# Rows of 258 words instead of 288 in the V operand of an attention kernel

## The edit

`V_ROW`, the length of a row of `v_hi`, is 258 words instead of 288. A row is then 1,032 bytes instead of 1,152. Each buffer still starts at a multiple of 512 bytes (`operand` asks for it), and holds 8 rows. Row n started at 1,152 n bytes of the buffer and now starts at 1,032 n bytes. A buffer takes 8,256 bytes in each partition instead of 9,216. `v_lo`, with rows of 256 words, is as it was.

```diff
     ONES = 2
     LINE = 512
-    V_ROW = D + 32
+    V_ROW = D + ONES
     BLOCK = 32
```

## The program it belongs to

```python
xn = layernorm(x)
q = xn @ wq.T + bq;  k = xn @ wk.T + bk;  v = xn @ wv.T + bv
attn = softmax((q @ k.T) * 256 ** -0.5)
ffn = xn @ W.T + b + xn @ (up_aux @ (lora_up @ (lora_down @ down_aux))).T
out = x + attn @ v + ffn
```

## Where the time went without the edit

| | |
|---|---|
| Time, median of 3 runs | 518.73 us (518.38 to 518.86) |
| The profiled execution's own time | 518.57 us |
| Its span in the trace | 516.8 us |
| Granted TensorE clock, mean | 1.00 |
| Busy: TensorE | 506.3 us (98%) |
| Busy: GpSimd | 373.7 us (72%) |
| Busy: VectorE | 367.4 us (71%) |
| Busy: ScalarE | 276.6 us (54%) |

### One profiled run, no edit

One profiled execution on the slowest core, in us unless ns is written; L12 is line 12 of the kernel. 1 busy time (PEld: TensorE's weight loads), 2 busy tenths in 40 slices (PEclk: granted clock), 3 DMA queues, 4 the chain that ended last, 5 costly groups with the idle time before them and its releaser, 6 DMA issues.

```text
span 516.8 us, 8100 instructions
## 1 busy us (share of the span) xinstructions
PE 506.3 (98%) x2948; PEld 448.6 (87%) x2948; DVE 367.4 (71%) x839; ACT 276.6 (54%) x589; POOL 373.7 (72%) x221
## 2 busy tenths in 40 slices
PE   5999999999999999999999999999999999999997
PEld 4677897989989898898989989898998989899897
DVE  4789866867589584885868767696758748376594
ACT  3746667365744747267381655736474462724450
POOL 2834785986789966999669979699678976671730
PEclk9999999999999999999999999999999999999999
DMA  8020004000040003200050100501002010000001
GB/s 238 39 82 0 1 33 173 1 41 2 26 179 1 41 1 109 96 2 41 1 197 8 42 2 0 204 1 42 0 35 90 1 42 1 41 1 2 41 9 74
DMA packets 8694, 25.04 MB, mean 48 GB/s; under 512 B 1850, under 2 KB 3792, under 8 KB 7760
## 3 DMA queue, kind: packets, MB, share of 16 engines
q1 hardware_dynamic: 7328, 24.38, 13.0%
q10 hardware_dynamic: 1328, 0.16, 0.2%
HBM read 16.15 MB, written 8.39 MB: 47 GB/s over the span
## 4 chain that ended last, share of the span: by engine, by line
PE 94%; DVE 1%; ACT 1%; issue 0%; DVEq 0%
PE o_ps L1078 12%; PE o_ps L1080 12%; PE o_ps L1079 12%; PE g_ps L998 10%; PE g_ps L1000 10%; PE g_ps L999 10%; PE s_ps L998 8%; PE s_ps L999 8%; PE s_ps L1000 8%; PE o_ps L998 1%; PE o_ps L999 1%; PE o_ps L1000 1%; ACT prod L607 1%; PE s_ps L1078 0%; PE s_ps L1080 0%
## 5 line engine op out<-in xcount | busy, mean ns | idle before, releaser
L507 POOL TENSOR_TENSOR p_lo<-s,p_hi 128x1024 fp32r<-128x1024 f32 x60 | 144.3, 2439 | 40.0 <-ACT p_hi L657 40.0
L650 ACT ACTIVATE s<-s,e 128x512 f32<-128x512 f32 x128 | 84.3, 714 | 116.3 <-DVE s L848 116.3
L1078 PE MATMUL o_ps<-v_hi,p_hi 128*128 128x258 f32 x480 | 136.5, 284 | 0.0
L1080 PE MATMUL o_ps<-v_hi,p_lo 128*128 128x258 f32 x480 | 136.0, 283 | 0.0
L1079 PE MATMUL o_ps<-v_lo,p_hi 128*128 128x256 f32 x480 | 135.8, 283 | 0.0
L1079 PEld LDWEIGHTS o_ps<-v_lo,p_hi 128*128 128x128 f32 x480 | 91.5, 191 | 1.6
L1078 PEld LDWEIGHTS o_ps<-v_hi,p_hi 128*128 128x128 f32 x480 | 90.2, 188 | 1.6
L1080 PEld LDWEIGHTS o_ps<-v_hi,p_lo 128*128 128x128 f32 x480 | 91.2, 190 | 0.0
L807 DVE SCALAR_TENSOR_TENSOR tile_max<-s_ps,e,tile_max 128x512 f32<-128x512 f32 x80 | 59.9, 748 | 32.9 <-PE s_ps L1000 30.7
L998 PE MATMUL s_ps<-xt_hi,zt_hi 128*128 128x512 f32 x192 | 75.0, 390 | 0.0
L999 PE MATMUL s_ps<-xt_lo,zt_hi 128*128 128x512 f32 x192 | 74.7, 389 | 0.0
(11 more groups left out here) (157 smaller groups left out, 988.8 us busy)
## 6 DMA issues: line engine op xcount, KB each, us to landing
out<-base SPq DMA_DIRECT2D x15, 512.0 KB, 2.7
x_sb<-in_L_attn_x SPq DMA_DIRECT2D x7, 1024.0 KB, 7.8
x_t<-in_x_t SPq DMA_DIRECT2D x6, 1024.0 KB, 5.8
x_sb<-in_L_attn_x SPq DMA_DIRECT2D x4, 256.0 KB, 6.7
out<-base SPq DMA_DIRECT2D x4, 128.0 KB, 1.9
s<-in_L_attn_wk SPq DMA_DIRECT2D x1, 256.0 KB, 3.1
s<-in_L_attn_wq SPq DMA_DIRECT2D x1, 256.0 KB, 6.2
s<-in_L_attn_wv SPq DMA_DIRECT2D x1, 256.0 KB, 6.9
```

Source lines behind the costliest of these rows:

```text
L507: nc.gpsimd.tensor_tensor(p_pair(g, p_lo_sb, j), s_pair(j), p_pair(g, p_hi_sb, j).bitcast(f32), ALU.subtract).then_inc(p_lo_made, 1)
L650: nc.scalar.activation(s[:, n, :], s[:, n, :], ACT.Exp, bias=e[b % 2][:, n:n + 1]).then_inc(p_made, 1)
L1078: nc.tensor.matmul(o[:, 0:D + ONES], hi, v_hi[i][:, n, 0:D + ONES], start=first, stop=False)
L1080: mm = nc.tensor.matmul(o[:, 0:D + ONES], lo, v_hi[i][:, n, 0:D + ONES], start=False, stop=last)
```

## On the chip

The edit hardly moved the run time (-0.21%).

| | before | after |
|---|---|---|
| Time, median | 518.76 us | 517.63 us |
| Ratio of the times, 95% interval | | 0.9979 (0.9972 to 0.9986) |
| The profiled execution's own time | 518.57 us | 518.32 us |
| Its span | 516.8 us | 516.5 us |
| First matmul with V to the last matmul | 453.97 us | 452.84 us |

The account below looks back on a forecast made before the run. The prediction took TensorE to bound the kernel, with nothing removed and the row shifts costing nothing: the sum was 0, so 518.73 us stays about 518.8 us, range 518.2 to 522.0.

Parts of the forecast that it names:

- the prediction's rate for a column: TensorE's matmuls: (228 - 121) / (512 - 258) = 0.42 ns a column, with about 13 ns of each matmul not columns.
- the change acts on the bound engine: Products of the weights with V on TensorE: 36% of the span, no idle time before them; the wait chain 94% matmuls.
- the sum of 0: Whole kernel: no instruction, column or byte removed, so 518.73 us stays about 518.8; within 0.2% given 0.54.
- the moved rows touch no more blocks of 16 to 128 bytes than aligned ones: Reads of v_hi: 1,032 bytes shifted by at most 56 bytes never touch one more block of 16, 32, 64 or 128.
- the price of the last two columns: Products with v_hi: every column priced at 0.42 ns, the 258 of v_hi taking no more than v_lo's 256 beside them.
- the rows at 128, 256 and 384 bytes past a multiple of 512 keep the pace of the rest: Reads of v_hi before the change: rows at these offsets were claimed to run as fast as the others.
- a start off the multiples of 128 bytes could cost but hardly gain: 896 matmuls from moved rows: eight extra columns each, 3.0 us, giving 521.8 us; slower 0.40, faster 0.06.

## Afterwards

### Why the prediction was wrong

**The cause of the outcome.** The kernel took 517.63 us instead of 518.76 (ratio 0.9979, 0.9972 to 0.9986), because TensorE, which is busy 98% of the span, streams rows of `v_hi` with 258 columns faster when they don't start on multiples of 128 bytes. The 96 products with V of a chunk of 512 queries took 11.463 us instead of 11.574. With the short rows alone and every other tensor in its old place the kernel took 517.58 us, the same gain. With rows of 290 words, longer than before and also off the multiples of 128 bytes, it took 516.38 us, so neither the shorter row nor the saved room is the cause. With rows of 288 words as before and the data of each moved by 8 bytes it took 518.04 us, beside 518.73 for the kernel before.

**It takes the two columns of ones.** In two more kernels the products read 256 columns of `v_hi` instead of 258, in 60 of the 96 matmuls of a chunk, and leave out most of the softmax's sum. The records give, in us:

| Layout of `v_hi` | columns read | 96 products of a chunk | whole chunk |
|---|---|---|---|
| rows of 288 words (before) | 258 | 11.574 | 30.647 |
| rows of 258 words (after) | 258 | 11.463 | 30.580 |
| rows of 288 words | 256 | 11.306 | 30.460 |
| rows of 258 words | 256 | 11.362 | 30.480 |

With 258 columns the rows of 258 words save 111 ns in the products; with 256 columns they lose 56. So the two extra columns cost (11.574 - 11.306) / 60 = 4.5 ns a matmul in rows of 288, and (11.463 - 11.362) / 60 = 1.7 ns in rows of 258. At the prediction's rate for a column they would cost 2 x 0.42 = 0.84 ns, an estimate. Rows of 260 and 290 words took 11.406 and 11.379 us with 258 columns; what they take with 256 was not measured.

**Step by step.**

- Right: the change acts on the bound engine. The stretch from the first product with V to the last matmul went from 453.97 to 452.84 us, by 1.13 us, as much as the median of all runs changed. TensorE waits once in that stretch, 0.54 us before and 0.53 after, so no wait on another engine has a part in it.
- Wrong, and the step that failed: the sum of 0. It said that the moved rows touch no more blocks of 16 to 128 bytes than aligned ones, hence cost the same. The count is right and does not decide: rows of 288, 258, 260 and 290 words touch equally many blocks of 16 bytes (65), and the 96 products of a chunk took 11.574, 11.463, 11.406 and 11.379 us. So a term of -1.13 us was put at nothing. The Trainium skill ("SBUF — State Buffer", Specifications) states lines of 16 bytes, with a price for each crossing to a new one; by that rule these four layouts would cost the same, and the traces don't agree.
- Wrong: the price of the last two columns. The prediction took each column at 0.42 ns, from the difference between 512-column and mixed matmuls, and never asked what 256 columns alone would cost. The two columns of ones cost 4.5 ns at aligned starts, so the tail that the change made cheaper was five times dearer than it looked. The rounded starts of the trace of before hid how uneven the pace is: by the records, one product with V starts 114 to 129 ns after the last, and 121 is only their mean.
- Not shown, and used: that the rows at 128, 256 and 384 bytes past a multiple of 512 keep the pace of the rest. By the records the three products of one row take from 352 to 370 ns in the first two tiles of a chunk, in an order that doesn't follow the row's place. That they ran alike in the mean said nothing of starts off 128 bytes.
- Wrong: that a start off the multiples of 128 bytes could cost but hardly gain. It was given 40% for slower and 6% for faster. With all rows 8 bytes off and nothing else moved the kernel took 518.04 us, ratio 0.9987 (0.9978 to 0.9996): faster, if by little. Missing evidence on such starts was evidence for neither side, and the range, 518.2 to 522.0 us, was laid almost wholly above the time of before.
- Not foreseen: part is given back. In a chunk the products with V won 111 ns, and the 512-column matmuls right behind them lost 44, so 67 ns a chunk were left (30.647 to 30.580 us). Thirteen chunks brought 0.87 us, the first nothing (32.447 and 32.453 us), and the last two the other 0.27.

**What stays open.** Which part of TensorE's reading makes the tail dear is not shown. It is not the moving operand by itself: with the weights `p_hi` and `p_lo` alone moved by 8 bytes, the 96 products of a chunk took 11.487 us instead of 11.574, just as with all rows of `v_hi` moved by 8 bytes, although in this kernel the matmuls of 512 columns behind them gave more than that back (30.660 us a chunk). The Trainium skill ("SBUF — State Buffer", Who interferes with whom) gives TensorE two read ports, one for the moving operand and one for the weight load, independent of each other; that run shows at least that the weights' address changes the pace of the stream. It is not the start of one moving operand against the last: with `v_lo` moved by 8 bytes the products took 11.597 us, more than before. And the offset past 128 bytes alone doesn't fix it, since rows of 258 and 290 words share it and took 11.463 and 11.379 us. A clash of the two reads at certain addresses could be behind this but was only argued, and it would also have to explain why rows of 288 words are the faster ones when 256 columns are read.

### What to carry to other kernels

Where TensorE is the bound engine, the layout of its operands is a knob of its own, even if no instruction, column or byte changes: here the row length alone (288, 258, 260, 290 words) moved the time from 518.7 to 516.4 us. Alignment to a round number is not a safe default, and neither is avoiding it: with 256 columns instead of 258 the aligned rows were the faster ones by 20 ns a chunk. Try a few row lengths and keep the one that measures best. Before pricing a few extra columns at the streaming rate, measure the pace from start to start with and without them, on a long run of equal matmuls, and count also what the matmuls behind them give back.

### What the runs showed of the hardware that was not expected

- At the same granted clock (1.00, the 2.4 GHz level), the pace of the 96 products of a chunk (64 of 258 columns and 32 of 256, fp32r) depended on where the operands lie: 11.574 us with rows of 288 words, on multiples of 128 bytes, 11.487 with the same rows 8 bytes off, and 11.463, 11.406 and 11.379 with rows of 258, 260 and 290 words.
- The two columns beyond 256 cost 4.5 ns a matmul in rows of 288 words and 1.7 in rows of 258, where two columns at the rate of a long row would be 0.84 (an estimate).
- Moving `v_lo` or the weights by 8 bytes made a chunk longer (30.73 and 30.66 us instead of 30.65). With the weights moved the products themselves were faster. In both, the first 512-column matmuls behind products with V took longer, 12 of them 2.750 and 2.764 us instead of 2.731, while a steady run of 12 takes 2.720 us.
- The pattern of starts repeats to the nanosecond: each of 13 chunks took 30.646 or 30.647 us before and 30.580 us after. A change of 0.2% is thus plain in one trace, though it takes many executions to show in the time.
